# Another sequence for the four opening tiles, products of the fifth between them, and forty turns of the identity ahead of the third and fourth

### What is the reference?

```python
def rat_write(res, y, wod_w, wab_w, wab_b, du_w, du_b):
    o_d = y @ wod_w.T                                  # part "wod"
    A_B = y @ wab_w.T + wab_b
    out, delta_low = o_d[..., :H], o_d[..., H:]
    ...
    delta = softplus(delta_low @ du_w.T + du_b)        # "low", "delta"
    A_neg = -softplus(A_logit)                         # "gates"
    A_bar = exp(delta * A_neg)
    B_bar = (A_bar - 1.0) / (A_neg - SSM_EPS) * B_proj
    ...
    return hs * A_full + out * B_full                  # "scale", "sum"

def rat_read(res, W, gamma, beta, num_outputs):        # "turn", "read"
    y = einsum('blhc,hoc->bloh', x, W)
    yn = (y - y.mean(-1)) * rsqrt(y.var(-1) + EPS)     # "stats", "norm"
    return yn * gamma + beta
...
low = einsum('bsd,hrd->bshr', layernorm(x), A)         # experts: need column sums of A
```

### What does the change do?

Tiles 0 to 3 get other places: the fourth tile's delta comes behind the second tile's reads, its gates behind the third tile's sum, its scale and sum later. The fifth tile's load and products (TensorE) move between the third and the fourth tile; the copies of these products out of PSUM (`wod_end`, VectorE and ScalarE) come behind the fourth tile's sum. The column sums of the expert weights move from inside the first MLP block to the place behind the third tile's sum entry (TensorE's first work after the second tile), and their weights are loaded earlier. Ahead of tiles 2 and 3, TensorE transposes the identity forty times into the bank of the first quarter, and only then waits for the tile's sum.

```diff
@@ PLACES (parts of a tile; cut to what moves past something)
- 'ZERO': {'turn0': 0.4, ... 'stats': 1.7, 'norm': 2.9},
+ 'ZERO': {'turn0': 0.5, ... 'stats': 1.7, 'norm': 2.3},
- 'ONE': {'turn0': 1.8, 'turn1': 1.9, 'read0': 2.2, ... 'read3': 2.7, 'stats': 3.0, 'norm': 3.4},
+ 'ONE': {'turn0': 1.8, 'turn1': 1.9, 'read0': 2.1, ... 'read3': 2.8, 'stats': 3.0, 'norm': 3.4},
- 'TWO': {'tile': 0.6, 'low': 1.0, 'delta': 1.4, 'gates': 2.0, 'scale': 2.8, 'sum': 3.2,
-         'turn0': 3.5, ... 'read3': 4.2, 'stats': 4.4, 'norm': 5.1},
+ 'TWO': {'tile': 0.7, 'low': 1.1, 'delta': 1.5, 'gates': 2.0, 'scale': 2.6, 'sum': 3.1,
+         'turn0': 3.5, ... 'read3': 4.3, 'stats': 4.6, 'norm': 4.7},
- 'THREE': {'low': 1.1, 'delta': 1.6, 'tile': 2.1, 'gates': 3.1, 'scale': 3.3, 'sum': 4.3,
-           'turn0': 4.5, ... 'read3': 5.3, 'stats': 5.4, 'norm': 5.5},
+ 'THREE': {'low': 1.2, 'delta': 2.9, 'tile': 3.3, 'gates': 3.7, 'scale': 4.5, 'sum': 4.8,
+           'turn0': 5.0, ... 'read3': 5.7, 'stats': 5.8, 'norm': 5.9},
+ 'FOUR': {'loado': -199.6, 'wod': -195.6, 'wod_end': -195.1},   # -200 + 0.4, 4.4, 4.9
...
- 's': 30.5,
+ 's': -196.8,                                                   # -200 + 3.2
@@ the list
                 for part, at in PLACES[table].items():
+                    if what == "a" and i == TB and part in PLACES["FOUR"]:
+                        continue
...
+        placed += [(at, ("a", TB, part, None)) for part, at in PLACES["FOUR"].items()]
@@ write_pe
             if part == "turn" and what == "a":
+                if q == 0 and i in (2, 3):
+                    wait_for_bank(pe, what, i, "turn", q)
+                    for j in range(40):
+                        nc.tensor.transpose(bank_of(what, i, "turn", q)[:, P * (j % 4):P * (j % 4) + P],
+                                            ident[:, :], ident[:, :])
                 pe.wait_ge(hs_ready, nth("sum", what, i))
                 turn_quarter(what, i, q)
@@ write_dve, write_act
-            if part == "wod":
+            if part == ("wod_end" if (what, i) == ("a", TB) else "wod"):
@@ write_sp
-            if part == "loado" and i:
+            if part == "loado":
                 load_oT(i)
+                if i == TB:
+                    move(wA[:, :, :], expA).then_inc(eA_loaded, 16)
@@ mix_sp
                 elif what == "t" and (i, q) == (0, 0):
-                    move(wA[:, :, :], expA).then_inc(eA_loaded, 16)
```

More of the change, by code:

```diff
@@ L93 @@
        'store': 23.87},
[L94 to L101, removed]
+ 'ZERO': {'turn0': 0.5,
+          'turn1': 0.6,
+          'read0': 0.8,
+          'turn2': 0.9,
+          'read1': 1.0,
+          'turn3': 1.3,
+          'read2': 1.4,
+          'read3': 1.6,
           'stats': 1.7,
-          'norm': 2.9},
+          'norm': 2.3},
  'ONE': {'turn0': 1.8,
          'turn1': 1.9,
-         'read0': 2.2,
-         'turn2': 2.3,
+         'read0': 2.1,
+         'turn2': 2.2,
          'read1': 2.4,
          'turn3': 2.5,
-         'read2': 2.6,
-         'read3': 2.7,
+         'read2': 2.7,
+         'read3': 2.8,
          'stats': 3.0,
@@ L115 @@
          'wod': 0.2,
-         'tile': 0.6,
-         'low': 1.0,
-         'delta': 1.4,
+         'tile': 0.7,
+         'low': 1.1,
+         'delta': 1.5,
          'gates': 2.0,
-         'scale': 2.8,
-         'sum': 3.2,
+         'scale': 2.6,
+         'sum': 3.1,
          'turn0': 3.5,
          'turn1': 3.6,
[L124 to L131, removed]
+         'read0': 3.8,
+         'turn2': 3.9,
+         'read1': 4.0,
+         'turn3': 4.1,
+         'read2': 4.2,
+         'read3': 4.3,
+         'stats': 4.6,
+         'norm': 4.7},
  'THREE': {'load': 0.1,
            'wod': 0.3,
[L134 to L149, removed]
+           'low': 1.2,
+           'delta': 2.9,
+           'tile': 3.3,
+           'gates': 3.7,
+           'scale': 4.5,
+           'sum': 4.8,
+           'turn0': 5.0,
+           'turn1': 5.1,
+           'read0': 5.2,
+           'turn2': 5.3,
+           'read1': 5.4,
+           'turn3': 5.5,
+           'read2': 5.6,
+           'read3': 5.7,
+           'stats': 5.8,
+           'norm': 5.9},
+ 'FOUR': {'loado': -199.6,
+          'wod': -195.6,
+          'wod_end': -195.1},
  'a': {0: -200,
@@ L1608, in program @@
                 made[part, what] = made.get((part, what), 0) + 1
-                assert q is not None or made[part, what] == i + 1
+                assert q is not None or part == "wod_end" or made[part, what] == i + 1
             if part == "turn" and what in "ae":
@@ L1813, in write_pe @@
             if part == "turn" and what == "a":
+                if q == 0 and i in (2, 3):
+                    wait_for_bank(pe, what, i, "turn", q)
+                    for j in range(40):
+                        nc.tensor.transpose(bank_of(what, i, "turn", q)[:, P * (j % 4):P * (j % 4) + P], ident[:, :],
+                                            ident[:, :])
                 pe.wait_ge(hs_ready, nth("sum", what, i))
```

### Where does the old version spend its time?

The page is one execution under the profiler, slowest core; times in us unless marked ns, Lnnn a source line. Parts: engine busy times, 40 slices in busy tenths (PEclk is TensorE's granted clock), DMA queues, the critical chain, the costliest instruction groups (busy, mean ns, idle before and its releaser), DMA issues.

```text
span 1646.8 us, 25168 instructions
## 1 busy us (share of the span) xinstructions
PE 1535.2 (93%) x9494; PEld 1172.6 (71%) x9494; DVE 1130.1 (69%) x1782; ACT 921.9 (56%) x1702; POOL 359.3 (22%) x346
## 2 busy tenths in 40 slices
PE   7989999999999987699999999899999999999985
PEld 6566666666666655578889787798878798885654
DVE  7778654888888878653472784883786864636777
ACT  5433445888888776355542565553657634542443
POOL 1635545565433420020002000002000002000000
PEclk8999999999999999599999999999999999999998
DMA  9676667999987944177667766567776666756542
GB/s 359 196 261 211 234 179 238 290 289 284 264 227 195 251 133 153 58 238 238 215 206 227 252 220 243 186 214 227 281 238 203 228 203 222 227 184 202 208 183 103
DMA packets 127609, 360.92 MB, mean 219 GB/s; under 512 B 15745, under 2 KB 45057, under 8 KB 111873
## 3 DMA queue, kind: packets, MB, share of 16 engines
q1 hardware_dynamic: 127200, 359.19, 67.9%
q10 hardware_dynamic: 288, 0.13, 0.0%
HBM read 273.15 MB, written 86.11 MB: 218 GB/s over the span
## 4 chain that ended last, share of the span: by engine, by line
PE 72%; DVE 14%; ACT 6%; DMA 4%; issue 3%; POOL 1%; SPq 0%; DVEq 0%; ACTq 0%; POOLq 0%
PE ps L1881 21%; PE ps L1893 9%; PE ps L1219 5%; PE ps L1206 4%; PE ps L1242 4%; DMA p_x<-in_x 4%; PE ps L1906 4%; PE ps L669 4%; PE ps L1824 3%; PE ps L1839 3%; PE ps L1790 3%; PE ps L1775 3%; ACT a_p L1348 3%; PE ps L1851 3%; DVE a_negmax L1278 1%
## 5 line engine op out<-in xcount | busy, mean ns | idle before, releaser
L1881 PE MATMUL ps<-m_y_split,m_win 128*128 128x512 f32 x1536 | 373.3, 397 | 2.7 <-issue 2.7
L1881 PEld LDWEIGHTS ps<-m_y_split,m_win 128*128 128x128 f32 x1536 | 284.5, 189 | 63.8 <-issue 7.1
L1278 DVE TENSOR_REDUCE a_negmax<-ps 128x1 f32<-128x640 f32 (+7 forms) x176 | 180.6, 1026 | 60.7 <-PE ps L1209 59.6
L1348 ACT ACTIVATE a_p<-ps,a_negmax 128x128 f32<-128x128 f32 (+7 forms) x256 | 188.6, 750 | 35.4 <-DVE a_negmax L1278 33.1
L1893 PE MATMUL ps<-m_wods,m_y_split 128*128 128x316 f32 x768 | 177.6, 320 | 1.1 <-DVE m_hT L2105 0.6
L2143 ACT ACTIVATE m_turned<-ps 128x512 f32<-128x512 f32 x128 | 75.1, 596 | 167.5 <-PE ps L1775 136.1
L1219 PE MATMUL ps<-ident,a_p 128*128 128x128 f32 x1152 | 157.1, 275 | 3.0 <-DVE a_pT L1291 2.3
L1206 PE MATMUL ps<-a_k,a_q 128*128 128x512 f32 (+3 forms) x384 | 123.5, 401 | 17.4 <-ACT a_p L1348 15.7
L1893 PEld LDWEIGHTS ps<-m_wods,m_y_split 128*128 128x128 f32 x768 | 127.9, 191 | 5.1 <-issue 3.2
L1219 PEld LDWEIGHTS ps<-ident,a_p 128*128 128x128 f32 x1152 | 122.9, 141 | 5.5 <-DVE a_pT L1291 3.6
L2301 POOL TENSOR_TENSOR m_scale<-m_scale,mhalf 128x2 f32<-128x2 f32 x16 | 11.9, 747 | 506.7 <-DVE m_scale L2041 506.7
(11 more groups left out here) (248 smaller groups left out, 3050.8 us busy)
## 6 DMA issues: line engine op xcount, KB each, us to landing
m_win<-mlp_in_split SPq DMA_DIRECT2D x128, 512.0 KB, 4.4
m_wods<-mlp_out_split SPq DMA_DIRECT2D x96, 316.0 KB, 3.3
p_xT<-in_xT SPq DMA_DIRECT2D x16, 1024.0 KB, 9.3
p_x<-in_x SPq DMA_DIRECT2D x16, 1024.0 KB, 10.7
a_q<-qk_split SPq DMA_DIRECT2D x64, 256.0 KB, 6.3
a_k<-qk_split SPq DMA_DIRECT2D x128, 128.0 KB, 6.7
mlp_in_split<-a_w_two SPq DMA_DIRECT2D x32, 512.0 KB, 5.4
m_hs<-in_x SPq DMA_DIRECT2D x15, 1024.0 KB, 5.7
```

The source lines that it names most:

```text
L1278: V.tensor_reduce(negmax[:, n % 4, 0:len(units[n][3])], by_head(n, score_banks(n)), AX_X, ALU.max, negate=True).then_inc(max_ready, 1)
L1348: m = S.activation(dst[:, j, :], src[:, j, :], ACT.Exp, bias=negmax[:, n % 4, j:j + 1], accum_out=rsum[:, si % 2, q * 4 + hh:q * 4 + hh + 1])
L1881: m = nc.tensor.matmul(bank_of("m", blk, step), win[s][:, wl, ic, :], y[k], start=(ic == 0 and p3 == 0), stop=(ic == HCH - 1 and p3 == 2))
```

### What were the times without the change?

| | |
|---|---|
| median of 3 runs | 1640.92 us (1637.83 to 1646.78) |
| profiled execution | 1649.0 us, span 1646.8 us, mean granted clock 0.972 |
| TensorE busy | 1535.2 us (93%) |
| VectorE, ScalarE, GpSimd busy | 1130.1 us (69%), 921.9 us (56%), 359.3 us (22%) |
| DMA | 360.92 MB, mean 219 GB/s |
| one pass of VectorE over 128x1536 (gates has one, sum four) | 1.76 us |
| end of the reads of tiles 1, 2 and 3 on TensorE | 661.56, 686.70 and 696.82 us |

### What was predicted before the run?

No engine is full between attention and first MLP block; TensorE waits for VectorE's sums and runs at 1.2 GHz. 15 us sooner y plus 3.9 us column sums, less 3 us for the clock, gave 1625 us, range 1614 to 1637.

### Did it help?

New time over old: 0.9971, so close to no change.

| | before | changed |
|---|---|---|
| median | 1640.89 us (20 runs, 1637.0 to 1649.65) | 1636.13 us (20 runs, 1631.94 to 1641.0) |
| ratio, 95% interval | | 0.9971 [0.9958, 0.9984] |
| profiled execution | 1649.0 us, span 1646.8 | 1639.76 us, span 1637.5 |
| mean granted clock | 0.972 | 0.979 |

The kernel became 0.3% faster, 4.8 us by the medians, where 16 us were forecast. The two profiled executions lie 9.2 us apart, about twice as far as the medians: the trace of before belonged to one of its long executions (of the twenty, fourteen took 1641.1 us or less and six 1644.57 us or more). The trace of the changed kernel, at 1639.76 us, lies 3.6 us above its own median.

The account below looks back on a forecast made before the run.

Parts of the forecast that it names:

- Step 1: Between the attention and the first MLP block: the first y turn comes near 689 instead of 703.97, 15 us sooner.
- Step 2: Opening tiles: second tile's reads end near 655, third tile's sum at 663.5 instead of 673.1, fourth's sum near 678.
- Step 3: TensorE, twice forty added turns: each forty 5.4 us at the high clock, ending 1 to 2 us after the sum.
- Step 4: First MLP block: the column sums, 32 matmuls, take 3.9 us out of the full MLP and go into waits.
- Step 5: Last wait, in front of y: the clock may fall as the products no longer fill it; 3 us taken off.
- The way to the other side: Sums and turns don't raise the clock: sums 8 us, each forty 9.9 us; time near before or above, 1645 us.

### Why the forecast had the direction and three times too large a gain

**What the change does, by numbers.** The median fell from 1640.89 to 1636.13 us, 0.3%. The four opening tiles are those that the first MLP block needs; y, their normed reads, can be turned only when the fourth tile is read and normed. The main cause of the gain lies ahead of that first turn of y: TensorE is kept busy through its waits for the opening tiles' sums and so works less at 1.2 GHz, and the fifth tile's products no longer stand between the fourth tile and y. Against a profile of the kernel before with a usual time (1640.07 us), the stretch from the first opening turn to the first turn of y went from 56.2 to 52.8 us. That the filled waits are needed is shown by trials: without the turns of the identity the changed kernel takes 1641.02 us and this stretch 60.3 us; with the column sums taken away from the front alone, 1640.38 us and 56.4 us; with 34 more turns in the sums' place, 1637.02 us and 51.2 us. So the gain hangs on TensorE being busy up to each sum, whatever it is busy with; the new places without this bring nothing. What the fifth tile's products bring by their new place was not tried alone.

**What the places did.** Counted from the first opening turn, the third tile's sum ended at 24.7 us instead of 33.3, but the fourth tile's, on which y hangs, at 43.0 us where it had ended at 42.7 in both profiles of before. The gain is made behind that sum: the first turn of y comes 9.9 us after it and not 13.5 us as in the usual profile of before, where TensorE reached the fourth tile 2.4 us after its sum and had the fifth tile's products, 4.54 us, still to do. The filled waits come in through VectorE, which now takes the third tile's statistics ahead of the fourth's sum and so waits for the third tile's reads: without the turns of the identity, with the reads at the low clock, the fourth sum ended at 47.6 us, with the column sums away from the front at 44.9, and with 34 more turns in their place, the reads all at the high clock, at 41.3 us.

**Step 1: the first turn of y 15 us sooner. Wrong in its base.** The forecast set 689 us for the changed kernel against 703.97 us read from the trace of before. That trace was of an execution of 1649.0 us, 8 us above the median, in which the clock stayed at 0.50 up to about 700 us. Another profile of the same program, at 1640.07 us, has 0.50 up to 680 us and 0.93 from 680 to 700 us, and its first y turn comes 7.9 us sooner, with the very same 11.6 us wait. Half of the forecast gain was thus the misfortune of one execution. The forecast knew the profiled time and the median and never asked where their 8 us lay. The Trainium skill, "TensorE: Matmul & The Clock Gate", in its part on the HAM clock gate, calls the count of slow products after a cold start run-variable: one kernel measures different counts in different runs. The two traces of before agree in kind: counted from the first opening turn, the same sequence came back to the high clock some 18 us later in one than in the other.

**Step 2: when the sums end. Near for the third tile, mis-sized for the fourth.** Counted from the first opening turn (it came 1.2 us later in the changed kernel's execution), the forecast put the end of the second tile's reads at 15.1 us, the third tile's sum at 23.6, the fourth's at 38.1 and the first y turn at 49.1 us; they came at 16.5, 24.7, 43.0 and 52.8 us. The mis-sized term is the path between the two sums, put at 14.5 us and measured at 18.3. The fourth tile's gates had only moved from ahead of the third tile's sum to behind it. The third tile's reads then took until 674.9 us, with the clock at 0.71 from 670 to 675 us and a wait of 1.64 us for ScalarE, which scaled y before it copied the turned quarters; and VectorE took the third tile's statistics and its norm, 2.2 us from 674.89 to 677.06 us, ahead of the fourth's sum. The 3.7 us by which the first y turn missed its forecast place are 1.1 us up to the third tile's sum and 3.8 between the sums, less 1.1 behind them.

**Step 3: forty turns cost 5.4 us and end 1 to 2 us behind the sum. Right in kind, high in size.** They took 4.53 us: the forecast took five times the 1.07 us that eight turns show alone, but forty in a row are shorter than that. They ended with the third tile's sum to 0.1 us and 0.53 us ahead of the wait's end for the fourth's. That the clock comes up by them is shown by the kernel before with the turns alone: 0.83 between 660 and 670 us where it had been 0.50. But that kernel took 1644.70 us, slower by 0.3%, since its turns ended 5.32 us ahead of the first sum, with the clock down again, and the second forty held up the fourth tile, whose sum was long done, for 5.7 us.

**Step 4: the column sums leave a full block, 3.9 us. Wrong.** In the stretch where they had stood TensorE was busy all the time, and the forecast took busy for needed. Right behind them it waited 0.62 us for h^T, the hidden values that VectorE writes for the MLP's second products: that chain was the limit, and the sums had covered it. Without them TensorE waits 3.40 us and then runs some microseconds at the low clock. From the start of the unbroken first MLP products to the sixth tile's products it is 114.3 to 114.4 us in all five traces with the sums there, and 114.9, 116.0 and 116.2 us in the three without: not 3.9 us gained but 0.5 to 1.9 lost.

**Step 5: 3 us off for a falling clock ahead of y. Right in kind, 2.1 against the trace used.** From the first y turn to the unbroken products it took 15.8 us instead of 13.8. But the usual execution of before loses as much there (16.2 us), so against it nothing is lost. Thirty-two turns in that wait make the y turns fast and the first products slow: 15.4 us.

**The sum.** Forecast: 15 + 3.9 - 3 = 16 us. Between the second profile of before and that of the changed kernel: 3.4 (first y turn) + 0.3 (to the products) - 1.7 (block) + 0.7 (rest) = 2.7 us; the medians of 20 runs say 4.8, and the interval 2.6 to 6.9. The other 2.1 us are not traced to a place. The changed kernel's profile, at 1639.76 us, was itself 3.6 us above its median; in another execution with the same front, the trial with turns ahead of y, the first y turn came 1.7 us sooner (51.1 us), so the 3.4 us may be low. The range held the median, the size did not: the two terms that failed are the 15 us, of which 7.9 were the long execution and 3.7 the late fourth sum, and the 3.9 us for the sums.

**The way to the other side**, that the added work would not bring the clock up, did not come: the clock is 0.91 in the changed kernel from 660 to 680 us.

### What carries over to other kernels?

Before a gain is read off a trace, compare its execution's time with the median: where it lies well above, find the stretch that is long, above all one at the low clock, and count the gain against a usual execution. A busy TensorE is no proof that work taken out of it is time won: look at the first wait behind that work, since it may have covered another engine's chain. Work that only holds the clock up must here reach up to the moment when the awaited data come: forty turns that ended 5.3 us too early brought nothing, and 2.0 us too early was not enough either. What runs past that moment costs nothing where the engine would wait again at once: in the two kernels that came to y soonest (51.1 and 51.2 us) the turns ended 1.6 us behind the third tile's sum, and the next wait, for ScalarE, was 0.25 us instead of 1.64. But forty turns in front of a sum long done held the fourth tile up for 5.7 us. And where work is moved from ahead of one step of a chain to behind it, look at the next step: here the third tile's sum came 8.6 us sooner and the fourth's not at all.

### What did the runs show that was not expected?

- The same program, with the same wait for the third tile's sum to 0.01 us, had TensorE at 0.50 for some 18 us more in one execution than in the other, at a price of 7.9 us at the first y turn and 5.5 us at the MLP.
- In the long one TensorE was busy for 20.00 of the 20 us from 680 to 700 us, with turns and reads of 128x128 and 128x64 and then the fifth tile's products, and the clock stayed at 0.50 all the while. It came up in the midst of those products.
- Turns of the identity, 128x128 in fp32, 0.113 us each (4.53 us for forty), held or raised the granted clock as real products did: 1.00 from 660 to 680 us with 74 of them, 0.91 and 0.94 in two executions with the sums and forty.
- A wait of 3.40 us in the midst of full MLP work was followed by a fall: the clock was 0.62 and 0.69 in the next two windows of 5 us. In another execution with the same wait of 3.41 us the windows show 0.94 and 0.72, and without turns a wait of 3.42 us stands in a block 1.1 us shorter; the price of such a wait differed from execution to execution.
